# Short float32 products of a graph attention layer as exact bf16 parts, and unread products while TensorE waits

## What was changed

Float32 values that a one-hot matrix multiplies are now cut into three parts by subtraction: `high` is a view of the upper 16 bits of each float32, and each part is what the upper bits of the part before leave. TensorE takes these views as bf16, with the bf16 one-hot matrix, in `to_nodes` (three products a column of edges, added up in PSUM) and `denominators` (one product with three parts side by side, which `read_den` adds). `to_edges` had such parts already; they are now made by subtraction from the view, without rounding copies. The steps that finish a block's rows are interleaved with those that make the parts. The order of TensorE's work in a chunk is changed, and products that nobody reads (`keep_busy`) are put at the start of the second convolution, into the start of the attention layer, and twice into each chunk's `gat_tensor`. Some tiles (`xs`, `xo`, `acc`) move onto tiles no longer in use.

```diff
+def high(ap):
+    return ap.bitcast(BF16)[..., 1::2]
+        def keep_busy(pe, n, open_group=False):
+            for _ in range(n):
+                pe.matmul(pb[3][:, 64:288], ident[:], wu_s[:, 0, 0:224], start=not open_group,
+                          stop=not open_group)
...
+                    keep_busy(pe, 34)
                     pe.wait_ge(s_wa, 8)
                     run(pe, lambda k, end: gcn2_tensor(pe, k, end), -1, 2)
...
-            ex = sc("ex", [P, UNROLL, TILES, HEADS])
-            xs = sc("xs", [P, 2 * D])
+            ex = sc("ex", [P, 3, TILES, 3, HEADS])
+            xs = wg[:, 1].rearrange("p i n -> p (i n)")
...
-            def whole_runs(dve, ch, k, u):
+            def whole_runs(dve, ch, k, u, before=None):
...
+                whole = ch.mark(dve.tensor_tensor(fl[:, :, 0, 0:HEADS]..., pre[:], ..., ALU.mult))
+                if before is not None:
+                    sum_ready = rows_added(dve, ch, *before)
+                ch.need(whole)
+                rest = ch.mark(dve.tensor_tensor(fl[:, :, 1], fl[:, :, 0], high(fl[:, :, 0]), ALU.subtract))
+                if before is not None:
+                    inverse = rows_inverse(dve, ch, sum_ready)
+                ch.need(rest)
+                dve.tensor_tensor(fl[:, :, 2], fl[:, :, 1], high(fl[:, :, 1]), ALU.subtract).then_inc(s_fl, 1)
+                if before is not None:
+                    rows_divided(dve, ch, inverse)
...
-                ch.step(dve.tensor_copy(rb[b, 0], rr[b]))
-                ch.step(dve.tensor_tensor(t, rr[b], rb[b, 0], ALU.subtract))
-                ch.step(dve.tensor_copy(rb[b, 1], t))
-                dve.tensor_tensor(rb[b, 2], t, rb[b, 1], ALU.subtract).then_inc(s_r3, 1)
+                ch.step(dve.tensor_tensor(rr[b, 1], rr[b, 0], high(rr[b, 0]), ALU.subtract))
+                dve.tensor_tensor(rr[b, 2], rr[b, 1], high(rr[b, 1]), ALU.subtract).then_inc(s_r3, 1)
...
# weigh, for the first half of a chunk
+                    x3 = ex[:, NUMB[u]]
+                    if g == 0 and a == 0:
+                        rest = ch.mark(dve.tensor_tensor(x3[:, :, 1], x3[:, :, 0], high(x3[:, :, 0]), ALU.subtract))
+                    elif g == 0:
+                        ch.need(rest)
+                        dve.tensor_tensor(x3[:, :, 2], x3[:, :, 1], high(x3[:, :, 1]), ALU.subtract).then_inc(s_xd, 1)
# read_den
-                dve.tensor_copy(dsum[b], pb[3][b, 0:HEADS]).then_inc(s_dc, 1)
+                dve.tensor_reduce(dsum[b], pb[3][b, 0:3 * HEADS].rearrange("p (i h) -> p h i", i=3),
+                                  AX.X, ALU.add).then_inc(s_dc, 1)
# to_nodes
-                    last = pe.matmul(pb[5][0:BP, 400:401 + HEADS], hot[:, (2 * u + j // HALF) % SLOTS, j % HALF],
-                                     fl[:, j], start=(j == 0), stop=(j == TILES - 1))
+                    for i in range(3):
+                        last = pe.matmul(pb[5][:, 400:401 + HEADS], hotb[:, (2 * u + j // HALF) % SLOTS, j % HALF],
+                                         high(fl[:, j, i]), start=(j == 0 and i == 0),
+                                         stop=(j == TILES - 1 and i == 2))
# denominators
+                    pe.wait_ge(s_xd, k + 1)
...
-                    last = pe.matmul(pb[3][0:BP, 0:HEADS], hot[:, (2 * u + g) % SLOTS, j], ex[:, u, g * HALF + j],
+                    last = pe.matmul(pb[3][:, 0:3 * HEADS], hotb[:, (2 * u + g) % SLOTS, j],
+                                     high(ex[:, NUMB[u], g * HALF + j].rearrange("p i h -> p (i h)")),
# gat_tensor, second half of a chunk
-                sums(pe, u, 1, range(0, 1))
-                for i in range(3):
-                    sums(pe, u, 1, range(i + 1, i + 2))
-                    if last < 2:
-                        to_nodes(pe, *nxt, range(i * (TILES // 3), (i + 1) * (TILES // 3)))
+                sums(pe, u, 1, range(0, 2))
+                if last < 2:
+                    keep_busy(pe, 2, True)
+                    to_nodes(pe, *nxt)
+                sums(pe, u, 1, range(2, 3))
                 if first < 2:
                     out_turn(pe, k - 1)
-                sums(pe, u, 1, range(4, 6))
+                sums(pe, u, 1, range(3, 5))
                 if last < 2:
                     to_edges(pe, k + 1)
...
# start of the attention layer on TensorE
                         turn_hot(pe, 0, 0, m)
+                    keep_busy(pe, 60)
                     turn_last(pe, 0, 0)
+                    keep_busy(pe, 3)
                     turn_back(pe, 0)
+                    keep_busy(pe, 5)
                     to_nodes(pe, 0, 0)
+                    keep_busy(pe, 6)
                     to_edges(pe, 0)
+                    keep_busy(pe, 6)
```

More of the change, by code:

```diff
@@ L66, in __init__, with mark, need @@
         self.eng, self.sem, self.base, self.n, self.gate = eng, sem, base, 0, gate
+    def mark(self, ins):
+        self.n += 1
+        ins.then_inc(self.sem, 1)
+        return self.n
+    def need(self, n):
+        self.eng.wait_ge(self.sem, self.base + n)
     def step(self, ins):
@@ L1387, in gnn @@
             cin = sc("cin", [HEADS, P])
-            fl = sc("fl", [P, TILES, HEADS + 1])
+            fl = sc("fl", [P, TILES, 3, HEADS + 1])
             tmp = sc("tmp", [P, TILES * (HEADS + 1)])
@@ L1393, in gnn @@
             dif = sc("dif", [P, 2, HEADS])
-            rr = sc("rr", [P, 2 * HEADS])
-            rb = sc("rb", [P, 3, 2 * HEADS], BF16)
+            rr = sc("rr", [P, 3, 2 * HEADS])
             et = sc("et", [P, TILES, HEADS])
-            ex = sc("ex", [P, UNROLL, TILES, HEADS])
-            xs = sc("xs", [P, 2 * D])
+            ex = sc("ex", [P, 3, TILES, 3, HEADS])
+            xs = wg[:, 1].rearrange("p i n -> p (i n)")
             ab5 = sc("ab5", [P, UNROLL, 2, HEADS])
@@ L1402, in gnn @@
             rd = sc("rd", [P, HEADS])
-            acc = sc("acc", [P, 2 * D])
-            xo = sc("xo", [P, 2 * D])
+            acc = arow[:, 0]
+            xo = wg[:, 0].rearrange("p i n -> p (i n)")
             nabT = sc("nabT", [P, 4])
@@ L1433, in gnn @@
             s_ms = sem("s_ms")
+            s_xd = sem("s_xd")
             s_xs = sem("s_xs")
@@ L1490, in whole_runs @@
                 ch.step(dve.tensor_tensor(pre[:], pre[:], t, ALU.max))
-                dve.tensor_copy(fl[:, :, HEADS], rec_f[:, u, LASTF])
-                dve.tensor_tensor(fl[:, :, 0:HEADS].rearrange("p j h -> p h j"), pre[:],
-                                  rec_f[:, u, LASTF].unsqueeze(1).to_broadcast([P, HEADS, TILES]), ALU.mult).then_inc(s_fl, 1)
+                dve.tensor_copy(fl[:, :, 0, HEADS], rec_f[:, u, LASTF])
+                whole = ch.mark(dve.tensor_tensor(fl[:, :, 0, 0:HEADS].rearrange("p j h -> p h j"), pre[:],
+                                                  rec_f[:, u, LASTF].unsqueeze(1).to_broadcast([P, HEADS, TILES]),
+                                                  ALU.mult))
+                if before is not None:
[8 more added lines that the diff above has]
+                    rows_divided(dve, ch, inverse)
             def leaky(dve, to, v):
@@ L1501, in node_maxima @@
                 as_self, ad = self_h[b, u, 2 * D:ROW3], side_c[b, u, 0:HEADS]
-                m, greatest = lk[b, 1], rr[b, HEADS:2 * HEADS]
+                m, greatest = lk[b, 1], rr[b, 0, HEADS:2 * HEADS]
                 dve.tensor_scalar(hp[b, 1:2], cb[b, u, 0:1], -1.0, BIG, ALU.add, ALU.mult)
-                dve.tensor_copy(rr[b, 0:HEADS], ad)
+                dve.tensor_copy(rr[b, 0, 0:HEADS], ad)
                 dve.tensor_tensor(lk[b, 0], mx[b], ad, ALU.add)
@@ L1516, in node_maxima @@
                 ch.step(leaky(dve, greatest, m))
-                t = tmp[b, 0:2 * HEADS]
-                ch.step(dve.tensor_copy(rb[b, 0], rr[b]))
-                ch.step(dve.tensor_tensor(t, rr[b], rb[b, 0], ALU.subtract))
-                ch.step(dve.tensor_copy(rb[b, 1], t))
-                dve.tensor_tensor(rb[b, 2], t, rb[b, 1], ALU.subtract).then_inc(s_r3, 1)
+                ch.step(dve.tensor_tensor(rr[b, 1], rr[b, 0], high(rr[b, 0]), ALU.subtract))
+                dve.tensor_tensor(rr[b, 2], rr[b, 1], high(rr[b, 1]), ALU.subtract).then_inc(s_r3, 1)
                 ch.step(dve.tensor_tensor(dif[b], lk[b, 0::2], greatest.unsqueeze(1).to_broadcast([BP, 2, HEADS]),
@@ L1542, in edge_weights, with weigh @@
                 dve.tensor_scalar(et[:], et[:], 0.0, None, ALU.min).then_inc(s_et, 1)
-            def weigh(dve, k, u, g):
+            def weigh(dve, ch, k, u, g):
                 dve.wait_ge(s_ex, k + 1)
@@ L1550, in weigh @@
                     v = rows[:, a:z, 0:2 * D].rearrange("p j (h c) -> p j h c", h=HEADS)
-                    w = ex[:, u, g * HALF + a:g * HALF + z].unsqueeze(3).to_broadcast([P, z - a, HEADS, HW])
+                    w = ex[:, NUMB[u], g * HALF + a:g * HALF + z, 0].unsqueeze(3).to_broadcast([P, z - a, HEADS, HW])
                     dve.tensor_tensor(v, v, w, ALU.mult).then_inc(s_ms, 1)
+                    x3 = ex[:, NUMB[u]]
```

(57 more changed lines are left out.)

## The program it belongs to

```python
h = relu(layernorm(x));  x = x + relu(conv2(relu(conv1(h))))
h = layer_norm(relu(layernorm(x)))
for W, a_src, a_dst in ((W1, as1, ad1), (W2, as2, ad2)):
    z = (h @ W).reshape(n, heads, ch)
    e = leaky_relu((z*a_src).sum(-1)[src] + (z*a_dst).sum(-1)[dst], 0.2)
    m = segment_max(e, dst);  ex = exp(e - m[dst]);  denom = segment_sum(ex, dst)
    out = segment_sum(z[src] * (ex / (denom[dst] + 1e-16))[:, :, None], dst)
x = x + relu(layernorm(x)) + elu(concat(out1, out2) + b) @ Wu + bu
```

## The kernel as it stood

| | before |
|---|---|
| median of 3 runs | 1684.75 us |
| the profiled execution: its time, its span | 1697.18 us, 1695.7 us |
| mean granted TensorE clock | 0.911 |
| TensorE busy (matmul) | 1467.2 us, 87% |
| TensorE weight load busy | 1069.0 us, 63% |
| VectorE busy | 1115.2 us, 66% |
| GpSimd busy | 828.8 us, 49% |
| ScalarE busy | 493.4 us, 29% |

### Its profile

One profiled execution on the slowest core, in us unless ns is written; L12 is line 12 of the kernel. 1 busy time (PEld: TensorE's weight loads), 2 busy tenths in 40 slices (PEclk: granted clock), 3 DMA queues, 4 the chain that ended last, 5 costly groups with the idle time before them and its releaser, 6 DMA issues.

```text
span 1695.7 us, 34899 instructions
## 1 busy us (share of the span) xinstructions
PE 1467.2 (87%) x11390; PEld 1069.0 (63%) x11390; DVE 1115.2 (66%) x2421; ACT 493.4 (29%) x1338; POOL 828.8 (49%) x1241
## 2 busy tenths in 40 slices
PE   3907999999947999996079999999999998999897
PEld 2705888888836888884056556566565665666564
DVE  8758867777723666664057766776767677668764
ACT  1523344333320111111113323322432333233231
POOL 1023221111115655553576786766758678666810
PEclk9957999999978999998569998988979999889998
DMA  7001222222453545443764565656656656665621
GB/s 162 2 4 41 75 75 75 93 76 73 133 142 83 148 149 145 149 145 100 212 177 135 160 199 160 177 144 179 173 139 183 179 168 177 175 173 153 188 79 37
DMA packets 113542, 222.03 MB, mean 131 GB/s; under 512 B 45690, under 2 KB 69179, under 8 KB 113258
## 3 DMA queue, kind: packets, MB, share of 16 engines
q0 software_dynamic: 39712, 127.12, 27.0%
q1 hardware_dynamic: 73712, 93.41, 19.3%
HBM read 176.00 MB, written 44.90 MB: 130 GB/s over the span
## 4 chain that ended last, share of the span: by engine, by line
PE 23%; issue 10%; DVE 9%; POOL 5%; DMA 3%; ACT 2%; SPq 0%; DVEq 0%; POOLq 0%; ACTq 0%
PE bank L1681 12%; POOL ring L1866 5%; PE bank L1662 5%; DVE ring L1552 4%; PE bank L1688 3%; DMA ring<-table,idx 2%; PE bank L1673 1%; DVE pre L1473 1%; PE bank L1695 1%; PE bank L1702 1%; ACT neg L1784 1%; DVE ash L1470 0%; DVE car L1481 0%; ACT pos L1787 0%; ACT ex L1777 0%
## 5 line engine op out<-in xcount | busy, mean ns | idle before, releaser
L1866 POOL DMA_INDIRECT ring<-table,idx x450 | 571.3, 1270 | 242.7 <-issue 136.8
L1681 PE MATMUL bank<-ring,hot 128*125 128x512 f32 x900 | 482.7, 659 | 6.0 <-DVE ring L1552 3.2
L1552 DVE TENSOR_TENSOR ring<-ring,ex 128x1536 f32<-128x1536 f32 (+2 forms) x75 | 249.6, 3356 | 19.6 <-ACT ex L1777 11.7
L848 PE MATMUL bank<-g_one,adj 125*128 125x257 bf16 x1875 | 248.9, 275 | 0.0
L1681 PEld LDWEIGHTS bank<-ring,hot 128*125 128x125 f32 x900 | 165.1, 204 | 125.6 <-issue 119.8
L848 PE MATMUL bank<-g_two,adj 125*128 125x257 bf16 x1875 | 218.6, 274 | 20.0 <-DMA g_two<-parts_d 20.0
L848 PEld LDWEIGHTS bank<-g_two,adj 125*128 125x128 bf16 x1875 | 184.4, 99 | 46.1 <-issue 20.4
L848 PEld LDWEIGHTS bank<-g_one,adj 125*128 125x128 bf16 x1875 | 173.5, 98 | 20.2
L1662 PEld LDWEIGHTS bank<-fl,hot 128*125 128x125 f32 x900 | 127.2, 214 | 46.5 <-issue 46.5
L1784 ACT ACTIVATE neg<-bank,nabT 128x125 f32<-128x125 f32 x100 | 28.2, 366 | 419.0 <-PE bank L1695 419.0
L905 POOL CAST src_v<-src_w 128x18 f32<-128x18 int32 x29 | 11.8, 406 | 252.5 <-DMA cut<-steps_d 252.5
(11 more groups left out here) (294 smaller groups left out, 2119.3 us busy)
## 6 DMA issues: line engine op xcount, KB each, us to landing
adj_d<-adj SPq DMA_DIRECT2D x26, 800.0 KB, 4.3
adj<-adj_d SPq DMA_DIRECT2D x26, 800.0 KB, 4.6
self_h<-table SPq DMA_DIRECT2D x29, 257.8 KB
ring<-table,idx POOLq DMA_INDIRECT x450, 3.9
table<-row SPq DMA_DIRECT2D x25, 257.8 KB
flags_d<-oh_k POOLq DMA_DIRECT2D x29, 172.0 KB, 4.3
rec_f<-flags_d SPq DMA_DIRECT2D x29, 172.0 KB
parts_d<-stage SPq DMA_DIRECT2D x25, 188.0 KB
```

The lines of the kernel that those rows point to most:

```text
L848: last = pe.matmul(bank[:, 0:w], tile[0:BP, k.slot(0, 2), s], G[g][:, s, lo:lo + w], start=(s == 0 and i == 0), stop=(s == NS - 1 and i == 2))
L1552: dve.tensor_tensor(v, v, w, ALU.mult).then_inc(s_ms, 1)
L1681: pe.matmul(pb[NUMB[u]][0:BP, :], hot[:, q, j], ring[:, q, j * ROW3:j * ROW3 + 2 * D], start=a, stop=z)
L1866: pool.indirect_dma_start(ring[:, q % SLOTS, j * ROW3:(j + 1) * ROW3], None, table3, bass.IndirectOffsetOnAxis(idx[:, u, t:t + 1], 0)).the ...
```

## A guess before measuring

The prediction took TensorE to bound the attention chunks of the kernel before. From 1684.75 us it subtracted 82 us for 25 chunks and 3 us for unread products at two phase changes, giving 1600 us, range 1570 to 1648.

## Timing with the edit

Faster: a run takes 2.6% less time than it did.

The changed kernel takes 1645.61 us (median of 4 runs, 1643.87 to 1647.59), beside 1687.06 us for the kernel before; the ratio is 0.9741, 95% interval 0.9681 to 0.98. It is faster by about 41 us, half of the 85 that were forecast.

A forecast was written before the change was run, and what follows sets the result against it.

The forecast's parts named there:

- TensorE's savings: In each attention chunk, bf16 denominators and products to the nodes, less 0.8 us of unread products, save TensorE 4.4 us.
- The unread products: At the two phase changes they fill waits, perhaps 3 us through a higher clock; in each chunk they cost 0.8 us.
- GpSimd's need: In each attention chunk, GpSimd's gathers need 18 times 1.295 us plus issue, 28.3 us.
- 30 us a chunk: Expected attention chunk time after the change, down from 33.3 us: 3.3 us off each of 25 chunks, 82 us.
- The way to a slower kernel: TensorE, waiting in every attention chunk, is granted only 0.70 clock; its work takes 36 us, the kernel 1752; slower 0.05.

## Looking back

### Why the direction was right and the gain only half of the forecast

The forecast said 1600 us: 82 us from 25 chunks going from 33.3 to 30 us, and 3 us from unread products at two phase changes. Measured were 1645.6 us, 41 less than before. That lies 2 us inside the upper end of the forecast's range, 1570 to 1648, and this was luck: no term of the sum stood for what took the other half.

**The main cause of the gain, and of its size.** TensorE's work per chunk fell by 4.2 us: 7.40 us of float32 denominators and products to the nodes became 2.31 us in bf16, and 0.92 us of unread products were added. With the denominators alone back in float32, 17 us of the gain were lost. A chunk shortened only from 33.1 to 31.1 us, because GpSimd's gathers then paced it, and these were held up by VectorE. From the first gather to the last the changed kernel takes 757.7 us, 30.3 us a chunk, and GpSimd waits for TensorE only 8.3 us of that, where it had waited 105. With two gathers of 18 fewer the changed kernel took 1602.6 us, 43 less. With all gathers kept and VectorE's multiplication of the rows replaced by a reduction of the same length that does not hold them, which leaves the rows unweighted, it took 1573.7 us, 72 less.

**TensorE's savings: right.** Denominators were to fall from 3.7 to 0.6 us a chunk and the products to the nodes from 3.7 to 1.5; the trace has 0.8 (two groups of 0.39) and 1.5. The unread products were put at 0.8 us and took 0.9. But the forecast took TensorE, 96% busy, for the one bound of the kernel before. With two gathers of 18 fewer that kernel took 1654.9 us, 30 less: late gathers had already held up some of its chunks.

**GpSimd's need: the step that failed.** It was put at 18 times 1.295 us plus the time of issue, 28.3 us a chunk, from the mean gather of the kernel before; it is 30.3. Of the 2.0 us between them 1.4 are the longer mean gather, the rest issue and waits. That mean is no property of the gather: alone one takes 0.95 us, and one that starts while VectorE weighs rows takes until 0.82 us after the weighing ends, 4.88 us in a chunk of the changed kernel. In the kernel before, GpSimd had a gather running in 153 of the 252 us of weighing, in the changed kernel in 212, and 44 and 71 of the 75 weighings held one up. The mean went to 1.371 us. With the weighing's multiplication of two SBUF inputs replaced by a reduction of one, of the same length, it fell to 0.999 us. The Trainium skill, "SBUF — State Buffer", section "Who interferes with whom", says that a VectorE instruction with two SBUF inputs contends with a GpSimd instruction that reads SBUF, and that the order of issue decides which of the two blocks. The trace agrees for a gather, whose indices lie in SBUF, that comes second. The other way round it shows no blocking: 17 of the nine-column weighings started while a gather was under way and took 4.96 to 4.97 us, as long as the others.

**30 us a chunk: too low.** The forecast allowed 1.7 us above GpSimd's 28.3. The changed kernel took 0.8 us above GpSimd's 30.3, and that is the ends of the layer: 64.6 us from the last gather to the end, less the 44.7 us of gathers ahead of the first sums, over 25 chunks. So the allowance was large enough, and the need below it was too low. Two us gained a chunk instead of 3.3 leave 33 us of the forecast unearned in the two profiled executions.

**The unread products: wrong in sign for one of the two places.** They were to fill waits and bring 3 us. At the second convolution they filled more than the wait: the data was there by about 520 us into the span, and TensorE was busy with them until 528.7. Without them the kernel took 1640.5 us, 5.1 less, and its attention layer began 6.0 us earlier. The start of the layer is the surer of the two, as the kernel before, timed beside each, differed by 2.4 us itself. At the start of the attention layer 62.9 us shortened to 55.9, of which the products to the nodes alone are 7.71 to 1.53 us; what the clock gave there was not tried apart. For the two in each chunk no gain and no cost can be told: 1648.6 us without them.

**The way to a slower kernel** was TensorE's clock falling to 0.70 as it waits in every chunk. It does wait, 98.9 us in all for the maxima, and after such a wait ten passes of the sums took 5.65 us instead of 4.46. But the stretch from 1200 to 1400 us has 0.92, against 0.91 before: a little more than a microsecond a chunk, in an engine that no longer sets the pace.

With the denominators in float32 again the kernel took 1662.6 us, 17 more for 78 us of TensorE work. So TensorE had slack in the changed kernel, as it must where another engine sets the pace.

Open stays how the rest of the 41 us divides between the products to the nodes and the new order of the steps, which no run tried apart, and how much of the 30 us that the kernel before gained from fewer gathers came from the clock or from the DMA bytes that went with them.

### What to carry to other kernels

When one engine is relieved, recompute the others' needs as if they never waited: a mean duration taken from a kernel in which an engine rests hides the holds that fall into its rests. For GpSimd gathers beside VectorE, count the unhindered gather and add what VectorE's long two-input instructions hold them for. Their full length is the upper bound: here they ran 252 us and held the gathers for 163, since a gather already under way when one starts goes on. An unread product that bridges a wait must end before the data lands; size it by the shortest wait.

### What the runs showed of the hardware

A multiplication on VectorE of two SBUF inputs and a reduction of one, over the same 4608 elements, take the same time (4.96 and 4.95 us), but a gather that GpSimd begins under the first took 4.88 us and under the second 0.95. A gather that is held ends 0.82 us after VectorE's instruction. A second input from PSUM does not hold it: under two instructions of 0.68 us that write the same tile, it took 1.32 us where both inputs were in SBUF and 0.94 where one was in PSUM. One SBUF input is not always enough to leave it free, though: in the changed kernel 5 of 8 gathers that began under a copy of 0.28 us, with over 0.15 us of it left, ended 0.83 us after it.

Between 1200 and 1400 us TensorE had a clock of 0.99 with 173.05 us busy (waits for the maxima 28.6 us in all between 820 and 1600 us, at most 3.2), 0.92 with 166.19 us busy (98.9 us, at most 7.5), and in the kernel before 0.91 with 191.59 us busy. So the sum of the idle time does not decide the clock by itself. What does stays open here.
